# One kernel, eight layers: a new instruction order in the Householder reduction of a 512 x 512 matrix, and the next panel's first norm moved into the panel update

## The diff under test

The column's code is cut into small functions, put together by `narrow_step` or `wide_step`. Which one is chosen by `split_sums = L > 4`. `narrow_step` has the order: the reduce, reciprocal and norm, spread, c, zy, y, v, zc, v1, pc, the inverse, jc, jd, icg, g, sg, base0, vm, base, X, the new column of VW. `wide_step` makes one product for both dots and sums them apart. The scalars `s` and the vector `v` are held twice. `je` has no accumulator output: its product is a further row of what the reduce sums. The tiny number comes from a further element of x, and the pair L477 is gone. sr stands behind half of the ax groups (L // 2), at width 1 behind all of them. At width 1 jb, jc and jd are plain products of one element a partition.

For each panel but the first of a phase (`ahead`), column 0's norm parts, root, c, v1, v and inverses are issued behind the copy of T1 and ahead of the additions to A; TensorE makes the norm's sum ahead of the update's matmuls. In the last panel of a phase the block that is no longer live is added to but not split.

```diff
-        XM = sb("XM", [P, 2, NB, 5])
+        XM = sb("XM", [P, 2, NB + 1, 5])
-        v = sb("v", [P, NB])
+        vs = sb("v", [P, 2, NB])
-        s = sb("s", [P, 16])
+        ss = sb("s", [P, 2, 16])
-                nc.gpsimd.memset(tiny[:, :], TINY / P).then_inc(made, 1)
+                nc.gpsimd.memset(XM[:, :, NB, :], math.sqrt(TINY / P)).then_inc(made, 1)
...
+            panels = range(ph * P // PW, (ph + 1) * P // PW)
+            split_sums = L > 4
+            SUM0 = 2 if split_sums else 1
+            ahead = lambda panel: panel in panels and panel > panels[0]
...
+                    def norm_parts(done, j):
...
+                        if j > 0:
+                            dve.wait_ge(ch, made["x"])
+                        V_.scalar_tensor_tensor(ja[:, ph:NB + 1], XM[:, q, ph:NB + 1, XC], 1.0, XM[:, q, ph:NB + 1, XC], ALU.mult, ALU.mult,
+                                                accum_out=part[:, 0:1])
+                        if j > 0:
+                            dve.wait_ge(masks_in, j)
+                        else:
+                            dve.wait_ge(mask0, 1)
+                            dve.sem_clear(mask0)
+                        if L > 1:
+                            V_.scalar_tensor_tensor(jb[:, live], x, 1.0, first, ALU.mult, ALU.mult, accum_out=part[:, 1:2]).then_inc(part_in, 1)
+                        else:
+                            V_.tensor_tensor(part[:, 1:2], x, first, ALU.mult).then_inc(part_in, 1)
+                        V_.tensor_tensor(R_1, x, XB[:, q, live, 2 * XC + 1], ALU.subtract).then_inc(ch, 1)
+                        r1_made = done.next()
+                        V_.scalar_tensor_tensor(prod[:, 0, live], x, 0.0, below, ALU.not_equal, ALU.mult).then_inc(ch, 1)
+                        made["nonzero"] = done.next()
+                        dve.wait_ge(ch, r1_made)
+                        V_.tensor_tensor(R_2, R_1, XB[:, q, live, 2 * R1 + 1], ALU.subtract).then_inc(xb_in, 1)
...
+                    def sign_norm(done, j, twice):
+
+                        s = ss[:, j % 2, :]
+                        if j > 1:
+                            dve.wait_ge(kept, j - 1)
+                        dve.wait_ge(ch, twice)
+                        V_.tensor_tensor(s[:, 7:8], s[:, 6:7], s[:, 3:4], ALU.mult).then_inc(ch, 1)
+                        made["c"] = done.next()
...
+                    def sum_parts(done):
+
+                        V_.tensor_reduce(y[:, live], ax[:, live, :], AX.X, ALU.add).then_inc(ch, 1)
+                        made["y"] = done.next()
...
+                    def narrow_step(done, j, k):
+
+                        q, J = j % 2, 2 * j
+                        first, x, below = column(q)
+                        pair_sums(done, j)
+                        twice = None
+                        if j > 0 or not made["ahead"]:
+                            twice = signed_norm(done, j)
+                        dve.wait_ge(sr_out, j + 1)
+                        if j > 0:
+                            spread(done, j, sr[:, 1:1 + 2 * J])
+                            sign_norm(done, j, twice)
+                        corrected(done, j)
+                        dve.wait_ge(ax_out, j + 1)
+                        sum_parts(done)
+                        if j > 0 or not made["ahead"]:
+                            reflector(done, j)
+                        shifted_column(done, j)
+                        if j > 0 or not made["ahead"]:
+                            leading(done, j)
+                        product_column(done)
+                        if j > 0 or not made["ahead"]:
+                            inverses(done, j)
+                        dve.wait_ge(ch, max(made["pc"], made["v"]))
+                        if L > 1:
+                            V_.scalar_tensor_tensor(jc[:, live], x, 1.0, pc[:, live], ALU.mult, ALU.mult, accum_out=part[:, 2:3])
+                            V_.scalar_tensor_tensor(jd[:, live], vs[:, q, live], 0.5, pc[:, live], ALU.mult, ALU.mult,
+                                                    accum_out=part[:, 3:4]).then_inc(part_in, 1)
+                        else:
+                            V_.scalar_tensor_tensor(part[:, 3:4], vs[:, q, live], 0.5, pc[:, live], ALU.mult, ALU.mult).then_inc(ch, 1)
+                            done.next()
+                            V_.tensor_tensor(part[:, 2:3], x, pc[:, live], ALU.mult).then_inc(part_in, 1)
+                        inverse_c(done, j, sr[:, 0:1])
+                        scales(done, j)
+                        base_column(done, j)
+                        scaled_x(done, j)
+                        masked_base(done, j)
+                        dve.wait_ge(ch, max(made["base"], made["vm"]))
+                        dve.wait_ge(dots_out, j + 1)
+                        V_.scalar_tensor_tensor(XM[:, 1 - q, live, XC], vm[:, live], dots[:, 0:1], base[:, live], ALU.mult, ALU.subtract).then_inc(ch, 1)
+                        made["x"] = done.next()
+                        update_column(done, j, dots[:, 1:2])
...
+                            (wide_step if split_sums else narrow_step)(done, j, panel * PW + j)
...
                         V_.tensor_copy(T1[:, c0:], turned[:, c0:]).then_inc(turn_sb, 1)
-                        for n, b in split_order(ph):
+                        made["ahead"] = ahead(panel + 1)
+                        if made["ahead"]:
+                            norm_parts(done, 0)
+                            signed_norm(done, 0)
+                            leading(done, 0)
+                            reflector(done, 0)
+                            inverses(done, 0)
+                        sp = ph if panel + 1 in panels else ph + 1
+                        for b in range(ph, sp):
+                            dve.wait_ge(upd_out, b - ph + 1)
+                            V_.tensor_tensor(A[:, b, c0:N], A[:, b, c0:N], M[:, b, c0:], ALU.add).then_inc(ch, 1)
+                            dve.wait_ge(ch, done.next())
+                        for n, b in split_order(sp):
...
                         act.wait_ge(turn2_out, 1)
                         act.sem_clear(turn2_out)
-                        act.sem_clear(scaled_in)
-                        act.sem_clear(tot_out)
                         nc.scalar.activation(T2[:, c0:], M[0:PAIR, NB - 1, c0:], ACT.Copy).then_inc(turn_sb, 1)
-                        split_parts(act, ph)
-                        next_step(act, 0, live, panel * PW + PW)
+                        if ahead(panel + 1):
+                            take_root(0)
+                        sp = ph if panel + 1 in panels else ph + 1
+                        split_parts(act, sp)
...
                             for m in range(ph, NB):
-                                if m == (ph + 1 if L > 2 else ph):
+                                if L > 1 and m == ph + L // 2:
                                     corrections()
...
-                            nc.tensor.matmul(tot[1 - q][:, 0:2], C.ones[:, :], tiny[:, :], start=True, stop=False)
...
-                        for used in (panel_in, part_in, sums_in, xb_in):
+                        for used in (panel_in, part_in, part2_in, sums_in, xb_in):
...
+                        if ahead(panel + 1):
+                            norm_sum(0)
                         pe.wait_ge(turn_sb, 2)
```

More of the change, by code:

```diff
@@ new lines, in sign_norm, with reflector @@
+                    def sign_norm(done, j, twice):
[5 more added lines that the diff above has]
+                        made["c"] = done.next()
+                    def reflector(done, j):
+                        q = j % 2
+                        first, x, below = column(q)
+                        s = ss[:, q, :]
+                        dve.wait_ge(ch, made["c"])
+                        V_.scalar_tensor_tensor(vs[:, q, live], first, s[:, 7:8], x, ALU.mult, ALU.add).then_inc(ch, 1)
+                        made["v"] = done.next()
@@ new lines, in masked_base, with update_column @@
+                    def masked_base(done, j):
+                        first, x, below = column(j % 2)
+                        dve.wait_ge(ch, made["base0"])
+                        V_.tensor_tensor(base[:, live], base0[:, live], below, ALU.mult).then_inc(ch, 1)
+                        made["base"] = done.next()
+                    def update_column(done, j, half_vp):
+                        J = 2 * j
+                        dve.wait_ge(scaled_out, j + 1)
+                        ins = V_.scalar_tensor_tensor(VW[:, live, J + 1:PAIR + J + 1:PAIR - 1], two(VW[:, live, J]), half_vp,
+                                                      two(pc[:, live]), ALU.mult, ALU.subtract)
+                        if j < PW - 1:
+                            ins.then_inc(ch, 1)
+                            made["w"] = done.next()
+                        else:
+                            ins.then_inc(panel_in, 1)
@@ new lines, in _ @@
+                    done = Count()
```

(41 more changed lines are left out.)

314 lines of the change are left out of this document (190 added, 124 removed).

## The program it belongs to

```
x = x + _L0_gnn_ref(layernorm(x), adj, ...)   # graph convolution and windowed LSTM
x = x + _L0_ffn_ref(layernorm(x), ...)        # top-2 mixture of 8 experts
x = x + _L1_gnn_ref(...); x = x + _L1_ffn_ref(...)
x = x + _L2_gnn_ref(layernorm(x), adj, ...)   # spectral layer
x = x + _L2_ffn_ref(...); x = x + _L3_gnn_ref(...); x = x + _L3_ffn_ref(...)
```

```
deg = sum(A, 0) + sum(A, 1) - diagonal(A)
L_norm = d_inv_sqrt[:, None] * (diag(deg) - A) * d_inv_sqrt[None, :]
_, U = eigh(L_norm)
agg = einsum('mn,bnd->bmd', U.T, features); h = relu(agg @ W1 + b1)
return einsum('nm,bmd->bnd', U, h @ W2 + b2)
```

## Where the time went without the edit

| what | us |
|---|---|
| time, median of 3 runs (lowest, highest) | 7037.88 (7037.35, 7040.46) |
| span of the profiled execution, first to last instruction | 7032.6 |
| PE matmul busy | 5280.7 |
| VectorE busy | 4595.9 |
| ScalarE busy | 2313.6 |

### Profiler output for the unedited kernel

One profiled execution on the slowest core, in us unless ns is written; L12 is line 12 of the kernel. 1 busy time (PEld: TensorE's weight loads), 2 busy tenths in 40 slices (PEclk: granted clock), 3 DMA queues, 4 the chain that ended last, 5 costly groups with the idle time before them and its releaser, 6 DMA issues. The chain is left out here.

```text
span 7032.6 us, 110639 instructions
## 1 busy us (share of the span) xinstructions
PE 5280.7 (75%) x33091; PEld 3792.1 (54%) x33091; DVE 4595.9 (65%) x27972; ACT 2313.6 (33%) x7361; POOL 17.9 (0%) x36
## 2 busy tenths in 40 slices
PE   5777666655555569988999995895574699876899
PEld 4666555555544435545666663563342467544676
DVE  7888888887878753337999999678444333424333
ACT  2222222222222224336778985110020133301333
POOL 0000000000000000000000000000000000000000
PEclk9999999999999999988999997997787799976899
DMA  0000000000000000000000000000010000000000
GB/s 37 2 2 2 2 1 1 1 1 1 1 1 1 1 20 1 0 35 19 6 4 6 6 4 8 1 1 1 1 48 1 12 0 0 9 0 13 0 0 24
DMA packets 23221, 48.24 MB, mean 7 GB/s; under 512 B 5673, under 2 KB 16322, under 8 KB 20930
## 3 DMA queue, kind: packets, MB, share of 16 engines
q1 hardware_dynamic: 22722, 42.40, 1.8%
HBM read 34.00 MB, written 8.39 MB: 6 GB/s over the span
## 5 line engine op out<-in xcount | busy, mean ns | idle before, releaser
L476 PE MATMUL h_M<-h_part,ones 128*128 128x2 f32 x1024 | 300.5, 363 | 576.2 <-DVE h_jd L384 576.2
L476 PEld LDWEIGHTS h_M<-h_part,ones 128*128 128x128 f32 x1024 | 256.4, 311 | 619.9 <-DVE h_jd L384 619.9
L1774 DVE SCALAR_TENSOR_TENSOR f_ACC<-f_yp,f_CG,f_ACC 128x128 f32<-128x128 f32 x1024 | 288.2, 344 | 461.8 <-DVEq L1772 461.8
L1719 PEld LDWEIGHTS f_yp<-f_W,f_hs 128*128 128x128 f32 x4096 | 490.1, 192 | 92.6 <-issue 91.8
L1653 PE MATMUL f_hp<-f_rows,f_W 128*128 128x512 f32 x1024 | 531.5, 601 | 5.1 <-ACT U L1663 3.1
L821 ACT ACTIVATE e_XD<-e_X,e_scal 128x60 f32<-128x60 f32 x2048 | 527.7, 333 | 17.5 <-DVEq L685 15.7
L1750 ACT ACTIVATE f_hs<-f_hp,f_b 128x512 f32<-128x512 f32 x512 | 347.6, 685 | 539.7 <-ACTq L1749 539.7
L471 PEld LDWEIGHTS h_ax<-h_XM,h_parts 128*128 128x128 bf16 x11520 | 508.8, 116 | 0.0
L1709 PE MATMUL f_hp<-f_XT,f_W 128*128 x1024 | 483.7, 600 | 33.0 <-PEq L2003 33.0
L436 ACT ACTIVATE h_VW<-h_v,h_s 128x8 f32<-128x8 f32 (+3 forms) x512 | 154.9, 302 | 1044.6 <-DVE h_s L388 1044.6
L1719 PE MATMUL f_yp<-f_W,f_hs 128*128 128x128 f32 x4096 | 493.5, 275 | 0.0
(11 more groups left out here) (688 smaller groups left out, 11242.6 us busy)
## 6 DMA issues: line engine op xcount, KB each, us to landing
f_S<-in_f_W SPq DMA_DIRECT2D x64, 128.0 KB, 2.4
X<-in_x SPq DMA_DIRECT2D x1, 4096.0 KB, 16.3
f_W<-in_f_W SPq DMA_DIRECT2D x2, 2048.0 KB
spill<-f_xts SPq DMA_DIRECT2D x16, 256.0 KB, 2.0
f_rows<-spill SPq DMA_DIRECT2D x16, 256.0 KB, 2.6
f_W<-in_f_W SPq DMA_DIRECT2D x4, 1024.0 KB
out<-X SPq DMA_DIRECT2D x1, 4096.0 KB, 11.1
h_A<-in_adj SPq DMA_DIRECT2D x1, 1024.0 KB, 5.4
```

The source lines that it names most:

```text
L476: nc.tensor.matmul(dots, C.ones[:, :], part[:, 2:4], start=True, stop=True).then_inc(dots_out, 1)
L1719: ins = nc.tensor.matmul(yp[:, u % 2, k, :], hs[:, u % 2, c, k * P:(k + 1) * P], W2[:, u * UC + c, :], start=(c == 0), stop=(c == UC - 1))
```

## Measured

Change in run time: -0.69%.

The changed kernel takes 6992.5 us (median of 4 runs, 6984.9 to 6993.9) beside 7037.6 us of the kernel before: ratio 0.9931, 95% interval 0.9917 to 0.9945. That is faster by 45 us; 6988 was forecast. The profiled execution spans 6989.8 us (before: 7032.6).

The account below looks back on a forecast made before the run. The prediction took each column's dependent VectorE-TensorE chain as the bound, no engine being full. Terms +12 - 7 - 20 - 23 - 9 - 3 = -50 us take 7037.9 to 6988 us (chance 0.76), range 6960 to 7022.

Parts of the forecast that it names:

- The order, narrow widths: Columns of widths 3, 2 and 1: the new instruction order saves 7, 20 and 23 us.
- Width 1's term: Width 1's 120 columns: spread no longer waits for c; -0.25 us early, -0.12 late, together -23 us.
- The order, width 4: Width 4's columns: +0.28 us early, through zero near column 10, -0.11 late; +12 us for 8 panels.
- The late term: Width 4, late columns: sr and zy come last, zy to jc falls from 1.11 to 0.98; -0.11 us with the tail.
- slower rival: sr behind more ax matmuls comes later, so spread gains nothing and ax or sr ends last: +24 us, 7062; chance 0.07.
- The tail: Behind jd to X, every width: with icg in front, VectorE's chain needs 0.85 us instead of 0.83, 0.02 more.
- the rival's mechanism: Behind jd, each 0.01 us more costs 5 us over 480 columns; 0.10 more takes the gain, 7038; chance 0.09.
- The norm during the update: 28 panel steps: column 0's norm made during the update saves 9 us; width 1 +0.06, widths 2 to 4 -0.52, -0.46, -0.34 each.
- The ends of widths: Last panel of each width splits one block less: 0.8 us each, four times, -3 us.
- je, L477 and the count: Dropping je's accumulator read and pair L477: 0 each; rival, only VectorE's instruction count matters: -73 us, 6965, chance 0.08.

Follow-up runs that it names:

- the run with bursts and fillers: Changed kernel with an order per width, plus unread matmuls: 16 behind each panel's update, 3 behind and 4 or 5 ahead of each column's dots; 6930 and 6968 us.
- 3 or 4 fillers a column: Changed kernel plus matmuls nobody reads in TensorE's idle time, 1 behind the dots and 2 or 3 ahead of them in each column; 6992.3 us.

## Review

### Why the prediction was right

**The order, narrow widths.** As forecast: spread behind sr and not behind c, c behind it for nothing. The run with c ahead of spread shows 23 us of it, that with sr's old place 14 at widths 2 and 1. Width 1's term was 4.5 us too small, and c is where it was mis-sized: the forecast has 0.14 us for it in early columns (0.20 sooner, 0.06 of it for sr) and nothing in late ones, some 8 us in all by my estimate; the run with c ahead of spread shows 0.19 to 0.20 in columns 1 to 4 and 12.7 us in all. The remaining 8 us of width 1's gain (plain products for jb, jc and jd, and the order behind zy) and width 3's 6 us have no run of their own.

**The order, width 4.** The term fits in size and shape: +0.26 to +0.29 us in columns 1 to 3, 0.03 in column 10, -0.05 to -0.13 in columns 11 to 15 (forecast +0.28, zero near column 10, -0.11). But one step is missing from it. "Moving the sums' matmul (sr) behind 24 instead of 12 of the 48 ax matmuls leaves ax's end where it is" stands under early columns and holds there. The late term then lets y follow zy at once and does not ask where ax ends; with sr in its old place y waits for ax there, 15.4 us at width 4. The number came out because the order and the place were changed together. That part was luck: the prediction gives sr's place no worth at width 4, and its slower rival counts it as a risk.

**The tail.** The chain behind jd was put at 0.85 us, and it is 0.85 (icg 237.17, X 238.02), ended by base, and with the dots to 0.02, as forecast. That each 0.01 there costs some 5 us bears out: 0.07 cost 34.9. So the rival's mechanism is real; the 0.10 it needed did not come.

**The norm during the update.** Forecast -9 for the 28 steps; the run without it shows 9.6 in them. Beside the kernel before they gain 7.1 only, since without the norm ahead they are 2.5 us longer than before, 1.6 of it at width 4 and 1.0 at width 3: the steps' own columns have the new order too (with width 4 as before, 1.1 us come back). By width the steps gained more than forecast at width 4 and less at width 2. At width 1 the norm ahead is worth nothing, and the trace shows the addition to A 0.45 us behind the update there.

**The ends of widths.** -1.5 for the three that can be read, where 3 x 0.8 = -2.4 was forecast: over-sized, with no run on it.

**je, L477 and the count.** The read of je is worth 1.9 us (forecast 0; 41 if the count decided). The pair L477 was not tried by itself; up to four matmuls a column of 512 columns each, in its place in the queue and ahead of the dots, changed nothing by 0.03 us.

**sr behind half of ax**, the slower rival, goes the other way: its place gains 29 us.

**The figures.** Up to the last X -48.7 us stand against -50. Behind it the code is the same, and its +5.9 lies within what that part varies by. Three figures do not follow from the prediction's own terms: 0.08 x 896 is 72 and not 73; 24 and 8 us either way of 6988 give 6956 to 7020 and not 6960 to 7022; and the tail's 0.02 "at every width" is 0.01 at width 2. None of them changes the reading.

What stays open: width 1 with y ahead of spread and icg left behind the dots was not tried, nor fillers without bursts or bursts without fillers, nor, with the level up, an order for widths 3 and 2 that takes icg out of the tail. The +0.7 us ahead of the first X has no experiment; with width 4's old order it is +0.4.

### What to carry to other kernels

In a stage of small dependent instructions, list the gap between each two links of the chain, and place every other instruction by it; which link comes last changes with the loop index, so an order is chosen by range and not once. When an edit moves two things, cost them together and apart, for a right sum can hide a step that nobody priced. And where TensorE waits more than it works, read its level from a matmul's duration, beside one of the same shape and with the same idle time ahead of it, and not from the printed clock alone.

### What the runs showed of the hardware

A printed clock of 1.00 is not always a measured one. Through the whole reduction of the kernel before and the one after, the page prints 1.00 and the matmuls run at the lower level, 1.2 GHz: the dots' sum over partitions takes 0.58 to 0.59 us in all 512 columns of both, and 0.38 in the runs in which the trace records the level as up. The idle time ahead of it counts too: in the run with bursts and fillers a sum that directly follows fillers takes 0.43 where the level is recorded as down. In the kernel after, the recorded clock is up for the first time from 2495.8 us on, 3.9 us into a run of matmuls that stand back to back:

```profile
2491.93 5.48 PE L2434 MATMUL g_PG<-g_AT,ones 128*1 128x512 f32 x8 [24.19 <-PEq L1605]
```

The Trainium skill (TensorE: Matmul & The Clock Gate, The HAM clock gate) has the lower level as what TensorE starts from and activity as what lifts it. The runs with bursts and fillers agree; that with 3 or 4 fillers a column shows TensorE busy for 461 of 522 us of width 1 with the sums at 0.59 us still. The prediction had a fall of the level double each sum; in the rows it is 0.38 to 0.59, a factor of 1.5. Work without a reader, bursts and fillers together, was worth 125 us of 6953 here, nearly three times what the change gave.

X waits for two events, and how soon it follows depends on which comes last: it starts 0.036 us behind base where base does, and 0.108 behind the dots where these do. In the trace the wait for the dots is an instruction of its own in VectorE's queue, 0.02 us long, which ends 0.06 behind the dots. y, behind ax, and spread, behind sr, start 0.04 after TensorE (236.33 and 1953.91 above). No run exchanged the two waits, so what makes the difference is not shown.
